# A row norm moved into the end of the memory stage, and projection weights loaded into the memory of used scores

### Which function is being tuned?

```python
def _L1_xattn_ref(hidden_states, memory_tokens, memory_mask):
    scale = 1.0 / jnp.sqrt(jnp.asarray(D, hidden_states.dtype))
    scores = jnp.einsum('bsd,bmd->bsm', hidden_states, memory_tokens) * scale
    scores = jnp.where(memory_mask[:, None, :], scores, neg_inf)
    attn = jax.nn.softmax(scores, axis=-1)
    readout = jnp.einsum('bsm,bmd->bsd', attn, memory_tokens)
    return jnp.where(valid_b[:, None, None], readout, jnp.zeros_like(readout))

def _diff_attn(query, Wq, Wk, Wv, Wo, lq1, lk1, lq2, lk2, g):
    q = (query @ Wq.T).reshape(B, T, 2 * H, D).transpose(0, 2, 1, 3)
    k = (query @ Wk.T).reshape(B, S, 2 * H, D).transpose(0, 2, 1, 3)
    v = (query @ Wv.T).reshape(B, S, H, 2 * D).transpose(0, 2, 1, 3)
    ...
    lam = jnp.exp(jnp.sum(lq1 * lk1)) - jnp.exp(jnp.sum(lq2 * lk2)) + LAMBDA_INIT
    attn = attn[:, :, 0] - lam * attn[:, :, 1]
    ...

...
x = x + _L1_xattn_ref(_layernorm(x, axis=-1), ctx_2048, mask_BxS2_bk0)
x = x + _L1_attn_ref(_layernorm(x, axis=-1), L1_attn_Wq, L1_attn_Wk, ...)
x = x + _L1_ffn_ref(_layernorm(x, axis=-1), ...)
```

### What was edited?

The memory stage now contains the row norm, tile by tile, by a helper that other stages use already. TensorE raises `summed` after each tile of the last memory block and ends with the transposes of the four tiles; ScalarE takes the roots and places the transposed tiles; VectorE adds, measures and scales one tile after another, the two tiles of batch 0 as soon as that batch is through. After the last memory block SyncE loads wq, wk and wv into memory that S occupies, once the 16 exponentials of batch 0 have read it. The block of `norm_stage` is gone, the projection waits for each weight by its own semaphore, and wo is loaded in the projection block. In that block the lambda steps of VectorE come behind its evictions of Q and K, and ScalarE's exponential behind its copies of V. To place the weights the tiles of all later stages are laid out ahead (`LateTiles`).

```diff
@@ memory_stage @@
+            sp.wait_ge(exp_done, MB * QT)
+            for name in ("wq", "wk", "wv"):
+                sp.dma_start(ffn.w[name][:, :, :], a[name]).then_inc(ffn.w_loaded[name], 16)
...
-            for slot in range(2):
-                use_probs(1, NB - 2 + slot, slot)
+            use_probs(1, NB - 2, 0)
+            pe.wait_ge(low_done, 2 * NB)
+            for q in range(QT):
+                pe.wait_ge(low_placed[q], NB + 2)
+                for i in range(BT):
+                    for probs, values in parts_of((PH, PL), (HIGH, LOW)):
+                        mm = nc.tensor.matmul(ps[:, 4 + QT + q, :], probs[:, 1, q, i * P:(i + 1) * P],
+                                              values[1][:, i, :], start=False, stop=False, skip_group_check=True)
+                mm.then_inc(summed, 1)
+            for t in range(TILES):
+                row_norm.turn(pe, t, t)
...
             place(NB - 1, 1)
+            nc.scalar.activation(warm[:, :], k.eps5[:, :], ACT.Sqrt)
+            for t in range(TILES):
+                row_norm.root(act, t)
+            for t in range(TILES):
+                row_norm.place(act, t, t)
...
-            dve.wait_ge(block_used, NB + 2)
+            dve.wait_ge(block_used, MB + 2)
             for t in range(TILES):
+                if t >= QT:
+                    dve.wait_ge(summed, t - QT + 1)
                 nc.vector.scalar_tensor_tensor(k.X[:, t, :], ps[:, 4 + t, :], FAC[:, t:t + 1], k.X[:, t, :],
                                                ALU.mult, ALU.add).then_inc(x_added, 1)
-            dve.wait_ge(x_added, TILES)
+                row_norm.take_moments(dve, t)
+                row_norm.scale(dve, t)
@@ diff_project @@
-        norm_stage(k, "n5_", loads)
...
+            for name in ("lq1", "lk1", "lq2", "lk2", "subln"):
...
+                sp.dma_start(w[name][:, :], src).then_inc(vectors_loaded, 16)
+            sp.dma_start(w["wo"][:, :, :], a["wo"]).then_inc(w_loaded["wo"], 16)
...
-            pe.wait_ge(loaded, 16 * len(w))
...
+                if n % DC == 0:
+                    pe.wait_ge(w_loaded[("wq", "wk", "wv")[n // DC]], 16)
...
-            act.wait_ge(lam_chain, 2)
-            nc.scalar.activation(exps[:, :], dots[:, :], ACT.Exp).then_inc(lam_exp, 1)
             act.wait_ge(parity_set, 4)
...
                 nc.scalar.copy(V[:, t, :], ps[:, t, :]).then_inc(proj_taken[1], 1)
+            act.wait_ge(lam_chain, 2)
+            nc.scalar.activation(exps[:, :], dots[:, :], ACT.Exp).then_inc(lam_exp, 1)
...
```

More of the change, by code:

```diff
@@ L1804, in first_parts, with memory_stage @@
                                      ALU.subtract).then_inc(self.low_done, 1)
-def memory_stage(k, a, memory):
+def memory_stage(k, a, memory, ffn):
     nc, ps = k.nc, k.ps
@@ L1828, in memory_stage @@
     x_added = k.sem("mem_x_added")
+    summed = k.sem("mem_summed")
     with ExitStack() as ctx:
@@ L1841, in memory_stage @@
         FAC = k.sb(ctx, "mem_fac", [P, TILES])
+        warm = k.sb(ctx, "mem_warm", [P, 1])
+        row_norm = RowNorm(k, ctx, "n5_", x_added)
         MASK = PB[:, :, :, :].rearrange("p s q n -> p (s q n)").bitcast(mybir.dt.uint8)\
@@ L1947, in place @@
                 nc.scalar.copy(PH[:, slot, 1, :], ps[:, slot * QT + 1, :]).then_inc(high_placed[1], 1)
-            nc.scalar.activation(DEN[:, 0:1], k.eps5[:, :], ACT.Exp)
+            nc.scalar.activation(warm[:, :], k.eps5[:, :], ACT.Exp)
             act.wait_ge(mask_loaded, 16)
@@ L2069, with __init__, name_semaphores @@
 TINY = 1e-30
[L2072 to L2090, removed]
+class LateTiles:
+    def __init__(self, k, a):
+        with ExitStack() as ctx:
+            self.packed = PackedWords(k, a, ctx)
+            with ExitStack() as shared:
+                self.tables = DiffTables(k, shared)
+            self.SG = k.sb(ctx, "f_SG", [P, 2, TOKENS])
+            self.H = k.sb(ctx, "f_H", [P, 2, TOKENS])
+            self.HH = k.sb(ctx, "f_HH", [P, RING, TOKENS], F32R)
+            self.HL = k.sb(ctx, "f_HL", [P, RING, TOKENS], F32R)
+            self.SQ = k.sb(ctx, "f_SQ", [P, D])
+            with ExitStack() as shared:
+                self.w = {n: k.sb(shared, "d_" + n, [P, DC, D]) for n in ("wq", "wk", "wv", "wo")}
+            self.WH = k.sb(ctx, "GUH", [P, RING, PAIR], F32R)
+            self.WL = k.sb(ctx, "GUL", [P, RING, PAIR], F32R)
+            self.DH = k.sb(ctx, "DNH", [P, 2, PAIR], F32R)
+            self.DL = k.sb(ctx, "DNL", [P, 2, PAIR], F32R)
+            self.packed.down_tiles(k, ctx)
+            self.w |= {n: k.sb(ctx, n, [P, DHW]) for n in ("lq1", "lk1", "lq2", "lk2")}
+            self.w["subln"] = k.sb(ctx, "subln", [P, 1])
+            self.share = k.sb(ctx, "share", [P, 1])
+            self.ssq = k.sb(ctx, "f_ssq", [P, TILES])
+            self.root = k.sb(ctx, "f_root", [P, TILES])
+            self.rinv = k.sb(ctx, "f_rinv", [P, TILES])
+            with ExitStack() as shared:
+                self.Q = k.sb(shared, "dQ", [P, DC, TOKENS])
+                self.KP = k.sb(shared, "dK", [P, DC, 2, TOKENS])
+                self.V = k.sb(shared, "dV", [P, TILES, D])
+            self.weights = Fp4Weights(k, self.packed, self, ctx)
+            self.PT = k.sb(ctx, "dPT", [P, DC, D])
+            self.MX = k.sb(ctx, "dMX", [P, BATCH, QT, P // DV, 2 * DC])
+            self.MT = k.sb(ctx, "dMT", [P, BATCH, 2, SEQ], F32R)
+            self.R = k.sb(ctx, "dR", [P, BATCH, SEQ])
+            self.ROOT = k.sb(ctx, "d_root", [P, BATCH, SEQ])
+    WORDS = 177 * 256
+    def name_semaphores(self, k):
+        self.w_loaded = {n: k.sem("loaded_" + n) for n in ("wq", "wk", "wv", "wo")}
+        self.packed.name_semaphores(k)
+        self.weights.name_semaphores(k)
@@ L2148, with diff_project @@
     TABLES = 8
-def diff_project(k, a, w, loaded, Q, KP, V, share, tables):
+def diff_project(k, a, late):
     nc, ps = k.nc, k.ps
+    w, w_loaded, Q, KP, V, share, tables = late.w, late.w_loaded, late.Q, late.KP, late.V, late.share, late.tables
+    vectors_loaded = k.sem("vectors_loaded")
     proj_ready = k.sem("d_proj_ready")
@@ L2169, in diff_project, with _ @@
         places = k.U[:, 0, :].bitcast(mybir.dt.int32)
-        def loads(sp):
-            for name, tile in w.items():
+        block = ctx.enter_context(nc.Block())
+        @block.sync
+        def _(sp):
+            for name in ("lq1", "lk1", "lq2", "lk2", "subln"):
                 src = a[name]
@@ L2175, in loads @@
                     src = src.broadcast_to([P, src.shape[1]])
-                sp.dma_start(tile[tuple([slice(None)] * len(tile.shape))], src).then_inc(loaded, 16)
-        norm_stage(k, "n5_", loads)
[L2179 to L2183, removed]
+                sp.dma_start(w[name][:, :], src).then_inc(vectors_loaded, 16)
+            sp.dma_start(w["wo"][:, :, :], a["wo"]).then_inc(w_loaded["wo"], 16)
         @block.gpsimd
@@ L2238, in _ @@
                 .then_inc(places_set, 1)
+            for m in range(DC):
+                dve.wait_ge(proj_ready, m + 1)
+                nc.vector.tensor_scalar(Q[:, m, :], ps[:, m, :], float(DHW) ** -0.5, None, ALU.mult).then_inc(proj_taken[0], 1)
+            for m in range(DC):
+                dve.wait_ge(proj_ready, DC + m + 1)
+                nc.vector.tensor_scalar(KP[:, m, 0, :], ps[:, DC + m, :], parity[:, 0:1], None, ALU.mult).then_inc(proj_taken[0], 1)
+            dve.wait_ge(places_set, 3)
             step = Chain(dve, lam_chain)
-            dve.wait_ge(loaded, 16 * len(w))
+            dve.wait_ge(vectors_loaded, 16 * 5)
             for i in range(2):
@@ L2250, in _, with diff_scores @@
             step(nc.vector.tensor_scalar(share[:, :], share[:, :], 1.0, None, ALU.add))
[L2251 to L2260, removed]
+def diff_scores(k, late):
     nc, ps = k.nc, k.ps
+    w, w_loaded, Q, KP, V, share, tables = late.w, late.w_loaded, late.Q, late.KP, late.V, late.share, late.tables
+    packed, weights = late.packed, late.weights
     heads = P // DV
@@ L2301, in diff_scores @@
     with ExitStack() as ctx:
-        PT = (w["wq"], k.sb(ctx, "dPT", [P, DC, D]))
+        PT = (w["wq"], late.PT)
         OS = (w["wk"], w["wv"])
@@ L2305, in diff_scores @@
         SQ = tables.slots[:, :, :, :, :].rearrange("p b q i n -> p (b q i n)").rearrange("p (c n) -> p c n", n=SEQ)
[L2306 to L2309, removed]
+        MX, MT, R, ROOT = late.MX, late.MT, late.R, late.ROOT
         row_norm = RowNorm(k, ctx, "n6_", x_added, (weights.UH, weights.UL))
@@ L2445, in project @@
                 pe.wait_ge(normed, 2 * (t // QT + 1))
+                if t == 0:
+                    pe.wait_ge(w_loaded["wo"], 16)
                 for c in range(DC):
@@ L2631, in __init__, with down_tiles, name_semaphores @@
         self.scales = k.sb(ctx, "GUS", [P, FC, PAIR], mybir.dt.float16)
+    def down_tiles(self, k, ctx):
         self.down_words = k.sb(ctx, "DN", [P, FC * D], mybir.dt.uint16)
         self.down_scales = k.sb(ctx, "DNS", [P, FC * D], mybir.dt.float16)
```

(25 more changed lines are left out.)

### What did one profiled run look like?

How to read it: one execution, slowest core, us unless ns; L and a number is a source line. 1 busy time by engine, 2 the same in 40 slices (tenths; PEclk the granted TensorE clock), 3 DMA queues, 4 the chain that set the end, 5 groups by cost and what they waited for, 6 DMA issues and landing times. The chain is left out here.

```text
span 1343.3 us, 24821 instructions
## 1 busy us (share of the span) xinstructions
PE 1162.1 (87%) x8379; PEld 697.9 (52%) x8382; DVE 898.8 (67%) x1354; ACT 603.1 (45%) x760; POOL 451.8 (34%) x247
## 2 busy tenths in 40 slices
PE   2889999899989999598787877699999698877998
PEld 1245555455545555244454433488888443554886
DVE  3967777677767772475776657566666516667884
ACT  1066767576756657155331253433566200542333
POOL 3367878687867769000810043000000110000000
PEclk9989999899989999799657987799999799998999
DMA  7865546355545211604120020255444306000000
GB/s 202 202 174 182 156 143 188 114 186 149 164 131 157 56 39 42 262 24 151 66 78 1 0 95 0 94 187 188 164 179 157 126 0 258 2 2 0 1 1 32
DMA packets 78020, 146.29 MB, mean 109 GB/s; under 512 B 10865, under 2 KB 48753, under 8 KB 72305
## 3 DMA queue, kind: packets, MB, share of 16 engines
q1 hardware_dynamic: 75568, 143.80, 33.2%
q10 hardware_dynamic: 2368, 1.31, 0.4%
HBM read 115.19 MB, written 1.05 MB: 87 GB/s over the span
## 5 line engine op out<-in xcount | busy, mean ns | idle before, releaser
L577 DVE TENSOR_REDUCE MX<-ps 128x512 f32 x448 | 293.2, 689 | 106.5 <-PE ps L732 85.3
L500 POOL TENSOR_TENSOR PS<-PR 128x1024 f32<-128x1024 f32 x128 | 302.1, 2374 | 118.4 <-ACT PR L639 98.1
L639 ACT ACTIVATE PR<-ps 128x1024 f32<-128x1024 f32 x256 | 251.8, 1023 | 135.8 <-PE ps L757 113.0
L732 PE MATMUL ps<-KST,QST 96*128 96x512 bf16 (+1 forms) x448 | 161.9, 391 | 20.1 <-issue 7.6
L757 PE MATMUL ps<-QST,KST 128*128 (+1 forms) x1024 | 161.1, 277 | 3.3 <-ACT PR L639 2.7
L770 PE MATMUL ps<-PR,V 128*32 128x256 f32 x2048 | 136.9, 385 | 0.0
L757 PEld LDWEIGHTS ps<-QST,KST 128*128 (+1 forms) x1024 | 99.5, 99 | 51.0 <-issue 9.0
L1933 ACT CAST HIGH<-RAW 128x2048 fp32r<-128x2048 f32 x31 | 59.2, 1910 | 86.6 <-PE ps L1879 51.0
L1998 DVE TENSOR_TENSOR LOW<-RAW,HIGH 128x2048 fp32r<-128x2048 f32 x31 | 71.1, 2292 | 27.5 <-ACT HIGH L1933 27.5
L770 PEld LDWEIGHTS ps<-PR,V 128*32 128x32 f32 x2048 | 54.2, 109 | 64.1 <-issue 37.9
L732 PEld LDWEIGHTS ps<-KST,QST 96*128 (+1 forms) x448 | 44.1, 98 | 83.0 <-issue 48.1
(11 more groups left out here) (378 smaller groups left out, 2090.2 us busy)
## 6 DMA issues: line engine op xcount, KB each, us to landing
KF<-in_ctx_t SPq DMA_DIRECT2D x32, 512.0 KB, 4.0
V<-in_ctx_v SPq DMA_DIRECT2D x64, 256.0 KB, 3.0
RAW<-in_mem_t SPq DMA_DIRECT2D x16, 1024.0 KB, 4.8
RAW<-in_mem SPq DMA_DIRECT2D x16, 1024.0 KB, 4.8
KST<-KHI SPq DMA_DIRECT2D x252, 64.0 KB, 2.2
ABS<-in_ternary SPq DMA_DIRECT2D x24, 512.0 KB, 4.7
KST<-KMID SPq DMA_DIRECT2D x128, 64.0 KB, 2.2
XN<-in_ternary SPq DMA_DIRECT2D x12, 512.0 KB, 3.5
```

The source lines that it names most:

```text
L500: nc.gpsimd.tensor_tensor(PS[:, i, :], PR[:, 2 * (i % 2), :], PR[:, 2 * (i % 2) + 1, :], ALU.add)\
L577: nc.vector.reduce_max(MX[:, j, q, bass.ds(2 * it + blk, 1)], ps[:, ROW_BANK[n], :], AX_X).then_inc(row_maxed, 1)
L639: nc.scalar.activation(PR[:, i % 4, :].rearrange("p (a n) -> p a n", a=2), ps[:, 2 * (i % 2):2 * (i % 2) + 2, :], ACT.Exp).then_inc(probs_ ...
L732: mm = nc.tensor.matmul(ps[:, bank, :], QST[0:SPLIT, bass.ds(g, 1), j, q * P:(q + 1) * P].rearrange("p g t -> p (g t)"), kst[0:SPLIT, j, b ...
```

### How fast was the old version?

| what | value |
|---|---|
| time, median of three runs | 1346.22 us |
| the profiled execution: its own time | 1345.03 us |
| its span in the profile | 1343.3 us |
| TensorE busy | 1162.1 us (87%) |
| VectorE busy | 898.8 us (67%) |
| ScalarE busy | 603.1 us (45%) |
| GpSimd busy | 451.8 us (34%) |
| DMA, mean over the span | 109 GB/s |

### What was expected?

The prediction took TensorE's standstill of 17 us between the last readout matmul and the first projection matmul as the place to gain. Its terms, 1346.2 - 9.9 + 2.1 - 1.0, gave 1337.4 us, range 1333 to 1341.5.

### Faster or slower?

The edit hardly moved the run time (-0.34%).

The changed kernel took 1342.61 us, the median of 13 runs (1341.18 to 1344.44), beside 1346.86 us for the kernel before, 13 runs on the same occasions: ratio 0.9966, 95% interval 0.9958 to 0.9974, or 4.2 us less. The forecast was 1337.4, with 1333 to 1341.5 as range. The profiled execution took 1341.75 us with a span of 1340.0 us. TensorE was busy for 1162.0 us, as before; VectorE's 905.4 us are 6.6 more.

The account below looks back on a forecast made before the run.

Parts of the forecast that it names:

- The norm and the loads: Between readout and projection: loads leave the path, the norm starts earlier, and the first projection matmul comes 9.9 us earlier.
- The chain of four tiles: Row norm on VectorE after the last factor: four tiles one after another take 12.73 us, as earlier in the kernel.
- the change of block: Between the norm's end and the first projection matmul: about 0.5 us.
- The tail: Behind the last V copy: table load of 1.28 us, exponential and three small VectorE steps delay the stage's end 2.1 us.
- The clock ahead of the projection: At the wq products: transposes in the shorter gap make TensorE lose less, 1 us back, up to 3 possible.
- The sum: Whole kernel: 1346.2 - 9.9 + 2.1 - 1.0 = 1337.4 us.
- the slower case: Weights delay the last memory block, the exponential's tail grows, 5 and 6 us, clock still low: about 1350; chance of slower 0.04.

### Why was the prediction wrong?

The main cause of the outcome: the change saved 10.6 us ahead of the projection, and the exponential and small steps for lambda that it moved to the end of the projection block gave 6.7 us of them back. With that exponential and VectorE's lambda steps put back early, and all else as changed, the kernel took 1335.05 us in place of 1342.61. With those steps moved alone, in the kernel before, it took 1351.50 us beside 1346.62.

**The norm and the loads: right.** The forecast was that the norm's tiles, begun when the last factor is done, would follow one another on VectorE at the pace of the same helper in an earlier stage, with the loads out of the way, and that the first product would come 9.9 us earlier. It came 10.6 us earlier, counted from the last factor (23.44 to 12.85 us). The chain of four tiles took 12.35 us where 12.73 was forecast, and the change of block behind it 0.3 where 0.5 was. (The forecast's own terms end at 1062.2, not at 1062.3 as it wrote; the 0.1 us decides nothing.) The weights had landed 14 us ahead. In the kernel before TensorE waited 5.4 us for the last of the nine loads on one semaphore, a vector of 0.5 KB, while wq had landed 9 us ahead of its first product; so part of what the early loads gave may lie in the separate waits, which was not tried alone.

**The tail: the mechanism named, the term mis-sized.** This is the step that failed. The tail is what stands behind the last V copy: the table load, the exponential and three small steps. The forecast counted it as a delay of 2.1 us. The delay was 2.7 us (1.10 to 3.78 from the last copy's start to the first product of the attention scores). But it was counted as a delay only, and the loss of clock, 4.0 us, was put at nothing in the sum. TensorE stands idle for 3.8 us in the tail, its granted clock falls in the wait, and the first scores run at 0.50, the 1.2 GHz level, for 5.3 us: 2.35 us more until the scores' row maxima are done. Filling the same wait with 22 transposes of no use kept the clock at 1.00 and brought back 2.15 us, so the fall needs the idle time. The idle time alone does not bring it about: with the weights loaded late, 3.43 us of idle left the clock at 1.00, and what decides is open. Another 1.69 us went in a stretch some 87 us later, where products ran at 0.76 in place of 1.00. This loss came when the tail alone was added to the kernel before and went when it was undone. How the one brings the other about is not shown; filling the wait did not cure it, and with the loads issued late it was absent although the tail was there.

The table load itself took 1.28 us, as before. The Trainium skill ("ScalarE activation tables: per-element evaluation and per-set limits", section "What a function is on this engine") gives 1283 ns between two functions of different sets, and the trace agrees. So the load's duration was no surprise; what the forecast left out is what the wait does to TensorE's clock.

**The clock ahead of the projection: missed.** The forecast counted 1 us back because the shorter gap has transposes in it. Nothing came back: the wq products, the first 32 of the projection, took 16.61 us beside 16.47. TensorE is still idle for 1.35, 2.06 and 0.93 us between its short groups of transposes, and the first 5.6 us of the products run at 0.50, against 5.3 us before. With 28 more transposes in those pauses they took 13.81 us, and the kernel 1338.59 us. The Trainium skill ("TensorE: Matmul & The Clock Gate", section "What's actually happening") says that the clock has two levels, 1.2 and 2.4 GHz, set by how busy the array has been. The trace agrees: the stretch of the first scores shows 0.50, the wq products 1.00 with the pauses filled and, as a mean of both levels, 0.83 without.

**The sum.** With the terms as measured: -10.6 for the start, +0.1 for the wq products, +2.7, +2.35 and +1.7 for the tail make -3.7 us; the medians differ by 4.2. The profiled spans differ by 3.3, since that execution of the changed kernel came to its last factor 1.1 us later and the rest, behind the late stretch, was 0.7 us shorter, neither of which the runs tie to the change. The forecast had -8.8. Of the slower case that it named, one part did not occur: the weights did not delay the last memory block, as ScalarE's rounding of that block waited 2.61 us for TensorE, in the kernel before and in the changed one alike, and not for the block's load. The other part did: the tail grew, by 4.6 us where that case had 6, and the clock of the wq products stayed low.

**The two parts do not add.** With the norm fused but the three weights loaded at the start of the projection block, the first product came 4.8 us later than in the changed kernel, yet the run took 1343.14 us, 0.5 more. The clock held in that kernel behind the last V copy and in the late stretch, which returned 3.8 us; the rest came back in the wq products and the wait. Whether early loads would be worth their 4.8 us once the tail is gone was not tried.

### What carries over to other kernels?

Small steps of other engines behind the last matmul of a block can be paid twice: as the wait (2.7 us here), and as the slower clock of the matmuls that follow (2.35 us here). Before moving a step, look for where its engine waits anyway (ScalarE here idles for 21.4 us ahead of its first copy of K) and put it there rather than at the block's end. When a gap shrinks but stays broken into pauses, count the following products at the clock that the trace shows behind such pauses, not at full speed.

### What did the runs show of the hardware?

- A wait of 3.43 us without work on TensorE, behind the last V product, lowered the granted clock with the pauses ahead of the projection filled (0.80 in the wait, 0.52 behind it) and not with the loads issued late (1.00 in both). The length of a wait alone did not decide.
- A wait of 2.7 us ahead of the spread of batch 1's inverse sums was followed by a granted clock of 1.00 in the kernel before and of 0.76 to 0.77 in five of the six profiles that have the exponential behind the V copies (1.00 in the sixth, with the loads issued late). The two profiled executions of the changed kernel agree there within 0.01 us.
- Transposes of the identity that compute nothing held the clock at 1.00: 22 in the wait behind the projection gained 2.0 us by the stretches (1.4 by the medians, within their noise), 28 in the pauses ahead of it 3.0 us (4.0 by the medians).
